# Decoder layer: row maxima folded in as three bf16 parts, early retention in the score banks, last group's scores in half units, new orders

**Profile.** How to read it: one execution, slowest core, us unless ns; L and a number is a source line. 1 busy time by engine, 2 the same in 40 slices (tenths; PEclk the granted TensorE clock), 3 DMA queues, 4 the chain that set the end, 5 groups by cost and what they waited for, 6 DMA issues and landing times.

```text
span 256.9 us, 6169 instructions
## 1 busy us (share of the span) xinstructions
PE 230.6 (90%) x2361; PEld 155.3 (60%) x2361; DVE 153.8 (60%) x424; ACT 137.2 (53%) x299; POOL 107.8 (42%) x152
## 2 busy tenths in 40 slices
PE   1979999999999899999998969999999986999980
PEld 0457656657666566765665745655555442899970
DVE  2357887768787978965796977675663430022130
ACT  2467756867774575767658565525415110744410
POOL 0154171214302445628241538564343662045654
PEclk9999999999999999999999999999999999899995
DMA  6970000000000630592000002010010214810100
GB/s 220 319 249 20 22 1 3 0 3 3 19 3 3 171 138 4 153 283 78 3 0 4 3 0 63 24 41 23 21 46 0 65 62 126 227 31 29 33 16 32
DMA packets 14476, 16.31 MB, mean 63 GB/s; under 512 B 1585, under 2 KB 11187, under 8 KB 14448
## 3 DMA queue, kind: packets, MB, share of 16 engines
q1 hardware_dynamic: 13168, 13.05, 17.1%
q0 software_dynamic: 1280, 2.87, 3.2%
HBM read 9.88 MB, written 6.32 MB: 63 GB/s over the span
## 4 chain that ended last, share of the span: by engine, by line
PE 73%; DVE 8%; DMA 5%; issue 5%; ACT 3%; POOL 2%; SPq 2%; POOLq 0%; DVEq 0%
PE bank_g L711 7%; PE bank_w L584 6%; PE bank_w L732 6%; PE bank_w L607 6%; PE bank_m L637 5%; PE bank_w L618 5%; DMA ctx_g<-in_ctx_t 3%; PE bank_k L743 3%; PE bank_k L541 3%; PE bank_g L503 3%; PE bank_g L481 2%; PE bank_w L706 2%; PE bank_g L472 2%; DVE max_neg L1031 2%; PE bank_g L530 2%
## 5 line engine op out<-in xcount | busy, mean ns | idle before, releaser
L870 ACT ACTIVATE prob<-bank_w 120x1024 f32<-120x1024 f32 x32 | 31.3, 1020 | 21.0 <-PE bank_w L618 21.0
L1031 DVE TENSOR_REDUCE max_neg<-bank_w 128x8 f32<-128x960 f32 x32 | 35.5, 1149 | 5.3 <-PE bank_w L584 5.2
L344 POOL TENSOR_TENSOR og_t<-o_work 128x512 f32<-128x512 f32 x8 | 10.2, 1278 | 31.4 <-ACT o_work L841 31.4
L711 PE MATMUL bank_g<-warm 128*128 128x512 bf16 x84 | 21.1, 379 | 0.0
L338 POOL TENSOR_TENSOR silu<-g_sb,g_sig 128x512 f32<-128x512 f32 x8 | 10.3, 1283 | 24.7 <-ACT g_sig L823 24.7
L411 POOL DMA_INDIRECT slots<-rows,to_slot x16 | 16.4, 1024 | 5.6 <-issue 5.1
L607 PE MATMUL bank_w<-q_nat,k_own 32*120 32x128 f32 x512 | 18.4, 280 | 0.0
L584 PE MATMUL bank_w<-k_own,q_nat 32*128 32x480 f32 x128 | 17.4, 613 | 0.7 <-ACT prob L870 0.4
L618 PE MATMUL bank_w<-max_own,ones 32*120 32x512 f32 x128 | 17.4, 612 | 0.3 <-DVE max_own L1039 0.3
L607 PEld LDWEIGHTS bank_w<-q_nat,k_own 32*120 32x120 f32 x512 | 15.3, 178 | 2.5 <-issue 1.6
L637 PEld LDWEIGHTS bank_m<-prob,v_aug 120*18 120x18 f32 x512 | 13.0, 98 | 5.9 <-issue 5.6
(11 more groups left out here) (148 smaller groups left out, 527.8 us busy)
## 6 DMA issues: line engine op xcount, KB each, us to landing
slots<-empty SPq DMA_DIRECT2D x8, 258.0 KB, 5.6
wi_e<-in_wi SPq DMA_DIRECT2D x8, 256.0 KB
wo_e<-in_wo SPq DMA_DIRECT2D x8, 256.0 KB
o_work<-slots SPq DMA_DIRECT2D x8, 130.0 KB, 3.4
out<-rows SPq DMA_DIRECT2D x8, 128.0 KB, 2.0
att<-slots SPq DMA_DIRECT2D x8, 128.0 KB, 2.7
ctx_g<-in_ctx_t SPq DMA_DIRECT2D x8, 120.0 KB, 2.6
x_all<-in_x SPq DMA_DIRECT2D x1, 768.0 KB, 8.5
```

Source lines behind the costliest of these rows:

```text
L711: pe.matmul(G0[:, :], warm[:, 0:P], warm[:, :], start=True, stop=True)
L870: act.activation(prob[b][:, 8 * u:8 * u + 8, :].rearrange("p h t -> p (h t)"), W[0:KEYS, 2 * u:2 * u + 2, :].rearrange("p a t -> p (a t)") ...
L1031: dve.tensor_reduce(max_neg[b][:, 2 * u:2 * u + 2, 0:PER], W[:, 2 * u:2 * u + 2, 0:PER * KEYS].rearrange("p a (h k) -> p a h k", h=PER), A ...
```

**Old kernel.**

| what | value |
|---|---|
| median of 3 runs | 259.13 us |
| profiled execution: its own time, its span | 258.75 us, 256.9 us |
| mean granted TensorE clock | 0.983 of full speed |
| PE busy | 230.6 us (90% of the span), 2361 instructions |
| DVE busy | 153.8 us (60%) |
| ACT busy | 137.2 us (53%) |
| POOL busy | 107.8 us (42%) |
| chain that ended last | PE 73%, DVE 8%, DMA 5%, issue 5%, ACT 3% |

**Task.**

```python
x = x + attn(layernorm(x))                 # 4 heads, chunks of 64, decay, gate
qh, kh, vh = heads(q @ wq.T + bq), ...     # cross-attention: 16 heads of depth 8
scores = einsum('bhqd,bhkd->bhqk', qh, kh) / sqrt(8)
out = einsum('bhqk,bhkd->bhqd', softmax(scores, axis=-1), vh)
x = x + out @ wo.T + bo
x = x + ffn(layernorm(x))                  # top-1 of 8 experts, 256 places each
```

**Change tried.** The maxima of both sequences of a group are split into three bf16 numbers whose sum is the float32 maximum (`hs`, four VectorE operations). They are laid out as 12 rows of each tile of 32, transposed by one bf16 product for each sequence against a bf16 identity (`m`), copied (`mo`), and added by 16 bf16 matmuls of 128 columns for each sequence (`ta`, `max_tile`), where there were four float32 matmuls of 512 columns. `m` and `mo` occur once in a group and no longer once in a sequence. Groups 0 and 1 use the score banks W0 and W1 for the retention's scores, output and mean square; the context products of groups 1 and 2 use W3. The last group's scores run as four units of two row tiles over the pairs W0 W1, W2 W3 and G0 G1. The first loads are split and reordered, one small operation that ordered GpSimd's scatters is gone, the fillers go from 123 to 66, and all orders are new.

```diff
@@ the maxima, TensorE and VectorE
             def m(b):
-                    pe.wait_ge(N["max_set"], 4 * g + 2 * b + 2)
-                    pe.transpose(K[:, 0:L], max_neg[b][:, :, :].rearrange("p i r -> p (i r)"), ident
-                                 ).then_inc(N["mt_done"], 1)
+            def m(g):
+                pe.wait_ge(N["parts_set"], g + 1)
+                take("K")
+                for b in range(GROUP):
+                    mm = pe.matmul(K[:, b * L:(b + 1) * L], max16[:, b, :, :].rearrange("p i r -> p (i r)"),
+                                   S16("ident"), start=True, stop=True)
+                mm.then_inc(N["mt_done"], 1)
+                until("K", N["mo_set"], g + 1)
...
             def ta(b):
-                    pe.wait_ge(N["mo_set"], 2 * g + b + 1)
-                    for i in range(TILES):
-                        mm = pe.matmul(W[0:KEYS, i, :], ones[rows_i, :],
-                                       max_own[b][rows_i, :, :].rearrange("p h t -> p (h t)"),
-                                       start=False, stop=True)
+                    if b == 0:
+                        pe.wait_ge(N["mo_set"], g + 1)
+                    for j in range(PER):
+                        for i in range(TILES):
+                            mm = max_tile(b, i, j, W[:, i, :])
...
+            def max_tile(b, i, j, to):
+                rows_i = slice(TILE * i, TILE * (i + 1))
+                return pe.matmul(to[0:KEYS, j * L:(j + 1) * L], pick[rows_i, j, :],
+                                 max_t16[rows_i, b * L:(b + 1) * L], start=False, stop=(j == PER - 1))
...
+            def hs(g):
+                def part(k):
+                    return max16[:, :, :, k * PER:(k + 1) * PER]
+                dve.wait_ge(N["max_set"], 4 * g + 4)
+                after(dve, N["mt_done"], g)
+                dve.tensor_copy(part(0), max_neg[:, :, :, :]).then_inc(N["split_step"], 1)
+                dve.wait_ge(N["split_step"], 3 * g + 1)
+                dve.tensor_tensor(max_rest[:, :, :, :], max_neg[:, :, :, :], part(0), ALU.subtract
+                                  ).then_inc(N["split_step"], 1)
+                dve.wait_ge(N["split_step"], 3 * g + 2)
+                dve.tensor_copy(part(1), max_rest[:, :, :, :]).then_inc(N["split_step"], 1)
+                dve.wait_ge(N["split_step"], 3 * g + 3)
+                dve.tensor_tensor(part(2), max_rest[:, :, :, :], part(1), ALU.subtract).then_inc(N["parts_set"], 1)
+            def mo(g):
+                dve.wait_ge(N["mt_done"], g + 1)
+                after(dve, N["t_done"], 2 * g)
+                dve.tensor_copy(max_t16[:, :], K[:, 0:T]).then_inc(N["mo_set"], 1)
@@ banks
+        last_scores = (W[:, 0:2, :], W[:, 2:4, :], G[:, :, :], W[:, 0:2, :])
+        last_backs = (W[:, 2:4, :], G[:, :, :], W[:, 0:2, :], W[:, 2:4, :])
+        def late_half(g):
+            return (W[:, 0, :], W[:, 1, :]) if g < EARLY_GROUPS else (G0[:, :], G1[:, :])
+        def kv_bank(g):
+            return (W[:, 3, :], "W3") if KV_FIRST <= g < KV_END else (K[:, :], "K")
+            def s_last(half):
+                names, to = ((("G0", "G1"), G), (("W0", "W1"), W))[half]
+                    for i in range(2):
+                        mm = score_tile(g, 1, 2 * half + i, to[:, i, :])
+            def t_last(unit):
+                b, half = divmod(unit, 2)
+                    for j in range(PER):
+                        for i in range(2):
+                            back_tile(g, b, 2 * half + i, j, last_backs[unit][:, i, :])
@@ first loads
             load_x(0, 0, GROUP)
-            sp.dma_start(early[:, :], early_d).then_inc(N["early_in"], 16)
+            sp.dma_start(early[:, 0:FIRST_W], early_d[:, 0:FIRST_W]).then_inc(N["early_in"], 16)
+            load_x(1, GROUP, 2 * GROUP)
+            sp.dma_start(early[:, FIRST_W:EARLY_W], early_d[:, FIRST_W:EARLY_W]).then_inc(N["proj_in"], 16)
             sp.dma_start(shapes[:, :], shape_d).then_inc(N["shapes_in"], 16)
             sp.dma_start(late[:, :], late_d).then_inc(N["late_in"], 16)
-            load_x(1, GROUP, 2 * GROUP)
-            sp.dma_start(shapes_w[:, :], shape16_d).then_inc(N["shapes16_in"], 16)
-            def rest(g):
-                load_x(2, 2 * GROUP, SEQS)
+            def rest(i):
+                load_x(2 + i, (2 + 2 * i) * GROUP, ((4, 8)[i]) * GROUP)
@@ orders, the starts of them
 ORDER_PE
-    fa:0 fa:1 fa:2 fa:3 fa:4 fa:5 fa:6 fa:7 xt:0 fa:8 fa:9 z:0 v:0 fa:10 xt:1 fa:11 fa:12 kv:0 z:1 qk:0 fa:13 fa:14
+    wp:0 fg:0 fg:1 fg:2 fg:3 fg:4 fg:5 xt:0 fh:0 fh:1 z:0 v:0 gg:0 fk:0 qk:0 kv:0 xt:1 kv:1 z:1 sc:0 v:1 gg:1 o:0
+    qk:1 ms:0 xt:2 kv:2 sc:1 z:2 wo:0 o:1 gg:2 fh:2 fh:3 fh:4 fh:5 xt2:0 ms:1 q:0 qk:2 xt:3 s0:0 v:2 wo:1 z:3 s1:0
+    sc:2 t0:0 m:0 xt2:1 ta0:0 q:1 v:3 o:2 t1:0 ta1:0 ms:2 pv0:0 s0:1 pv1:0 gg:3 pt:0 s1:1 kv:3 ot:0 qk:3 xo:0 t0:1
...
+    fg:8 xt2:7 fg:9 ot:5 q:7 fg:10 t1:6 ta1:6 xo:5 fg:11 fg:12 fg:13 fg:14 fg:15 fg:16 fg:17 s0:7 fg:18 zt:5 sl0:7
+    lg:5 sl1:7 pv0:6 pv1:6 tl0:7 m0:7 rk:5 tl1:7 al0:7 al1:7 pt:6 m1:7 tl2:7 al2:7 ot:6 tl3:7 xo:6 al3:7 fg:19 pv0:7
 ORDER_SP
-    we:0 init:0 rest:0 ctx:0 we:1 ctx:1 init:1 init:2 ctx:2 init:3 ctx:3 ctx:4 ctx:5 ctx:6 init:4 we:2 we:3 we:4
+    rest:0 ctx:0 sh:0 ctx:1 rest:1 init:0 init:1 ctx:2 init:2 init:3 init:4 init:5 init:6 init:7 ctx:3 we:0 ctx:4
```

More of the change, by code:

```diff
@@ L29 @@
 PAIR = 2 * (DEPTH + 1)
+PARTS = 3
+EARLY_GROUPS = 2
+KV_FIRST, KV_END = 1, 3
 GATE_FLOOR = -43.0
@@ L47 @@
[L47 to L56, removed]
@@ L193, in build @@
         v_aug = [sb(f"v_aug{i}", [KEYS, GROUP, HEADS, PAIR]) for i in range(3)]
-        max_neg = two("max_neg", [P, TILES, TILE])
-        max_own = two("max_own", [P, PER, L])
+        max_neg = sb("max_neg", [P, GROUP, TILES, PER])
+        max_rest = sb("max_rest", [P, GROUP, TILES, PER])
+        max16 = sb("max16", [P, GROUP, TILES, TILE], BF16)
+        max_t16 = sb("max_t16", [P, T], BF16)
         prob = two("prob", [KEYS, HEADS, L])
@@ L240, in build @@
             r_step r_expd tmid_set tb_set rsum_set weight_set rank_done own_set
-            idx_set carried weights_in tt_done tok_out h_done gelu_set eo_done eo_set returned""".split()
+            idx_set weights_in tt_done tok_out h_done gelu_set eo_done eo_set returned""".split()
         N = {n: sem(n) for n in names}
-        x_in = [sem(f"x_in{i}") for i in range(3)]
+        x_in = [sem(f"x_in{i}") for i in range(4)]
         slots_set = sem("slots_set")
@@ L260, in until, with take_scores, until_scores @@
             free_when[bank] = (signal, count)
+        def take_scores():
+            for signal, count in sorted({free_when[b] for b in SCORE_BANKS if b in free_when}, key=lambda f: f[0].name):
+                nc.tensor.wait_ge(signal, count)
+        def until_scores(signal, count):
+            for b in SCORE_BANKS:
+                until(b, signal, count)
         def seqs(g):
@@ L416, in set1, with setp @@
             def set1(i):
-                pool.memset(max_neg[i][:, :, :], 0.0).then_inc(N["clear_set"], 1)
+                pool.memset(max16[:, :, :, :], 0.0).then_inc(N["clear_set"], 1)
+            def setp(i):
+                pool.wait_ge(N["shapes_in"], 16)
+                pool.tensor_copy(pick[:, :, :], S("own_row").unsqueeze(2).to_broadcast([P, PER, KEYS])
+                                 ).then_inc(N["pick_set"], 1)
             def setv(i):
@@ L468, in v @@
             def v(g):
+                if g == 0:
+                    pe.wait_ge(N["proj_in"], 16)
                 pe.wait_ge(N["xt1_out"], g + 1)
@@ L495, in sc @@
                 pe.wait_ge(N["gated"], g + 1)
-                take("G0")
-                take("G1")
+                banks, names = late_half(g), late_names(g)
+                take(names[0])
+                take(names[1])
                 for b in range(GROUP):
@@ L502, in sc @@
                             at = (c * GROUP + b) * L
-                            mm = pe.matmul((G0, G1)[i][:, at:at + L],
+                            mm = pe.matmul(banks[i][:, at:at + L],
                                            kk[par][rows_i, b, c:c + 2, :].rearrange("p c t -> p (c t)"),
@@ L514, in o @@
                 pe.wait_ge(N["att_set"], 2 * g + 2)
-                take("G0")
+                o_bank, name = late_half(g)[0], late_names(g)[0]
+                take(name)
                 for b in range(GROUP):
@@ L528, in ms @@
                 pe.wait_ge(N["sq_set"], g + 1)
-                take("G1")
-                pe.matmul(G1[:, :], S("mean"), o_sq, start=True, stop=True).then_inc(N["ms_done"], 1)
-                until("G1", N["lnms_set"], g + 1)
+                take(late_names(g)[1])
+                pe.matmul(late_half(g)[1], S("mean"), o_sq, start=True, stop=True).then_inc(N["ms_done"], 1)
+                until(late_names(g)[1], N["lnms_set"], g + 1)
             def wo(g):
@@ L580, in piece @@
                         pe.wait_ge(N["q_set"], g + 1)
-                    take("W")
```

(115 more changed lines are left out.)

183 lines of the change are left out of this document (102 added, 81 removed).

**After the run.** Change in run time: -4.1%.

| | before | after |
|---|---|---|
| median of 10 runs | 260.22 us (257.58 to 262.38) | 252.11 us (247.22 to 254.03) |
| ratio after to before | | 0.9588, 95% interval 0.9494 to 0.9683 |
| profiled execution: its own time, its span | 258.75 us, 256.9 us | 251.43 us, 249.6 us |
| mean granted TensorE clock in it | 0.983 | 0.970 |

The kernel became faster: by 8.1 us in the medians and by 10.7 us by the ratio (0.0412 of 260 us). The ratio compares the executions of either kernel whose clock was least disturbed; for the changed kernel these are three of twelve, with 247.22 to 249.85 us at a mean clock of 0.976 to 0.983, while the other nine, the profiled one among them, took 250.98 to 254.03 us at 0.962 to 0.971.

A forecast was written before the change was run, and what follows sets the result against it. The prediction took TensorE to bound the kernel where the change acts, and latency to bound the last groups. Its sum was 259.1 - 10.1 (additions and transposes) - 3 (front) - 2.5 (last groups) = 243.5 us, range 236 to 253 us.

The forecast's parts named there:

- TensorE sets the time in the middle of the kernel: At 20 to 40 and 60 to 80 us TensorE is nearly always busy; work removed shortens the run almost one for one.
- The piece: Each of sixteen additions of the maxima on TensorE: from 1.09 to 0.45 us, a gain of 0.64 us.
- The transposes: Transposing the maxima on TensorE: two bf16 products at about 0.2 us a group, a gain of 0.4 us each.
- the sum of these terms: Six groups with TensorE full: 12 x 0.64 for adding maxima plus 6 x 0.4 for transposing them, 10.1 us.
- the term for VectorE: VectorE trades sixteen spreading products for eight copies and 32 small splits: about even, not the limit, no gain or loss.
- TensorE's clock: Feared near the end: fewer fillers could lower the clock, 0.87 there already, and add time; no size given.
- The strongest way to the other side: Both sequences' maxima split and transposed before the first addition: 2 us exposed in eight groups, 259.5 us; no separate chance.
- The front: Before the first groups: context loaded earlier, fewer columns first, 26 fillers gone, two more banks; a gain of 3 us.
- The last group: At the latency-bound end: half units let maxima, products and exponentials overlap, a gain of perhaps 2.5 us.

**Why the prediction was right in direction and too high in gain.**

I had forecast 243.5 us, a gain of 15.6 us; the kernel went from 260.22 to 252.11 us, a ratio of 0.9588, which is 10.7 us. The measured time lies inside the range of 236 to 253 us, by 0.9 us. The main cause of the gain is the cheaper addition of the maxima: with float32 matmuls put back in that piece alone the kernel took 259.72 us, ratio 0.9938 in place of 0.9588, so that 9.1 of the 10.7 us hang on it by the ratios, and 7.6 of 8.1 us by the medians.

**TensorE sets the time in the middle of the kernel, and what leaves it shortens the run one for one.** Right for the addition alone: in float32 one of the sixteen pieces takes 1.05 us at full clock, in bf16 0.40 us, and 7.6 (medians) to 9.1 us (ratios) of the 10.4 us between them are in the time. The piece was sized well, too: 0.45 us forecast, 7.5 / 16 = 0.47 measured, where the old form took 1.09. The transposes were sized well too, at 0.2 us forecast for a group and 0.3 measured. Yet the sum of these terms, 10.1 us, did not appear between the first scores of group 0 and those of group 7: that stretch (the middle, below) went from 140.55 to 139.17 us.

**The step that failed is the term for VectorE**, put at nothing as "about even, and is not the limit", and with it the sum that let all of TensorE's saving through. TensorE did shed 10.9 us of busy time in that stretch (2.0 of them fillers), but its idle time rose from 7.3 to 16.8 us. I had read from the 97 to 99% of busy time before that there was no other limit close by. There was: VectorE's chain from the scores to the transposed maxima. As a sum "about even" was right (VectorE was busy 153.8 us before and 157.6 after, 150.0 with GpSimd held back); but the change put four short operations in a row ahead of TensorE's transpose, and some of VectorE's operations on SBUF stood still while GpSimd worked on two SBUF tensors. A split step on 32 numbers takes 0.19 us alone and took 1.20 and 1.70 us beside GpSimd's products of 1.27 and 1.78 us, each ending 0.04 us after them. The Trainium skill says in "SBUF — State Buffer", section "SBUF: two separate sides", that a VectorE operation in a two-port mode, or one with two SBUF inputs against a GpSimd operation that reads SBUF, shares a pair of ports with GpSimd that the first of the two locks for its whole instruction, while the other blocks. The trace agrees for those products, with the 0.04 us; it differs for GpSimd's scaling of rows, which reads SBUF too and beside which a step with two SBUF inputs kept its 0.19 us. With GpSimd held back at five places, and nothing else changed, the kernel took 247.76 us instead of 252.11, and the stretch 130.60 us instead of 139.17. With only one of the three parts made it was 130.8 us. By the ratios (0.9465 and 0.9536 against 0.9588) the gain in the whole time is 3.2 and 1.4 us, within the intervals; in the traces what follows the stretch became 5.2 and 4.2 us longer.

**The second loss is TensorE's clock.** I had feared it near the end only. It fell to 0.50, from 2.4 to 1.2 GHz, in the middle, after TensorE had waited 2.3 and 1.2 us behind the split and again after 2.1 us before the transposed rows of group 6. The output product of the retention, 1.05 to 1.16 us elsewhere, takes 1.77 us then. With eight fillers in each of these two waits, and the long steps of the split as long as before, the stretch took 136.17 us instead of 139.17, the clock in the profile was 0.985 instead of 0.970, and the kernel took 248.13 us instead of 252.11 (2.1 us less by the ratios, within the intervals). Near the end, where I had feared it, the clock did not fall: from the first scores of group 7 on it was 0.94 before and 0.95 after. That only two levels exist is also what the Trainium skill says, in "TensorE: Matmul & The Clock Gate", section "What's actually happening"; the windows of this trace from 64 to 66 and from 153 to 155 us show 0.50, in agreement.

**Both together make up the shortfall.** With GpSimd held back and fifteen fillers where the clock still fell, the kernel took 244.39 us (242.65 to 245.62), ratio 0.9359, a gain of 16.7 us by the ratio; the forecast gain was 15.6. Its middle took 129.07 us, 11.5 less than before, against the 10.1 forecast. Beside the kernel with fillers alone, at the same clock, that is 7.1 us, about the price of GpSimd's operations, and the clock's is some 3 us. That the totals agree so closely is in part luck: from the first scores of group 7 to the end that kernel takes 80.1 us, where the one before took 79.0 and the forecast had a gain of 2.5. The changed kernel takes 76.2 there. One reason for the longer end is that the rows of group 5 now wait for the scatter of group 3 out of the same buffer (VectorE 3.0 us idle for it).

**The strongest way to the other side** was named as the split and transpose of both sequences ahead of the first addition, at 2 us in each of eight groups. The wait is real, 2.3 us at group 1 and 1.4 us at group 6, but not in each group: the waits before the transposes sum to 3.8 us, against 2.6 us before. The forecast had the right place and no reason for its size, which in this trace is what GpSimd happens to do beside it.

**The front** was put at 3 us and gained 3.1 us up to the first scores of group 0 (37.35 to 34.26 us); kernels with the same list up to there started them between 32.90 and 34.62 us. What in it is due to the loads, to the missing fillers or to the banks was not tried. **The last group** was put at 2.5 us; from its first scores to its last product with the values the trace gained 2.9 us, of which the half units explain at most 1.9 in the trace (15.4 us without them, 13.5 with them, and half clock in part of the former). Twenty fillers fewer in that stretch are a rival that was not tried. In the time of the whole kernel their share could not be told from zero (253.15 us without them, 252.11 with them, overlapping intervals).

**What to carry to other kernels.**

When an engine at 97% or more is relieved, cost the next chain as latency, step by step, and not as that engine's busy sum; a few steps of 0.2 us ahead of the full engine's in-order list are worth more attention than their sum. Put the timelines of VectorE and GpSimd side by side at each such step: a short VectorE operation that ends just behind a GpSimd one is a wait, although it is booked as busy, and a semaphore wait on GpSimd can give it back (8.6 us of a stretch here). And where TensorE must wait, weigh fillers for that wait before removing any: sixteen of them, 3.3 us of work in idle time, made the stretch 3.0 us shorter and the median 4.0 us lower.

**What the runs showed of the hardware.**

A VectorE operation on 32 numbers in SBUF is recorded as 1.20 or 1.70 us long while GpSimd works on two SBUF tensors, and 0.19 us beside GpSimd's scaling of rows; reductions out of the score banks (PSUM, 2.22 us for two) kept their length beside the same operations. TensorE's clock can halve after waits that are short beside the whole: 1.2 and 0.6 us were followed by a dip at 44 us in the kernel with GpSimd held back, while the changed kernel's own profile has the same two waits there and no dip. The twelve executions of the changed kernel had mean clocks from 0.962 to 0.983 and times from 247.2 to 254.0 us, so what the clock does is not fixed by the program alone. Four runs with fillers in the two long waits lay between 247.0 and 249.3 us; four are few, and the kernel before spread over 4.8 us too (257.6 to 262.4). Sixteen products of 32 rows and 128 columns, spread over four row tiles, took 0.40 us in bf16 (0.025 us each) and 1.05 us in float32 (0.066 us each, in two instructions), a factor of 2.6.
